# A wait of TensorE for its own count behind the turning of a pair's sums, in a two-layer graph network

### What is the reference?

```python
def reference(x, src, dst, ...):        # x: 6250 x 512 f32; src, dst: 100000 edges, sorted by dst
    # layer 0
    agg = segment_sum(x[src], dst, num_segments=N)
    h = (1.0 + eps) * x + agg
    h = relu(batch_norm(h @ W1 + b1, g1, be1))      # W1: 512 x 1024
    h = relu(batch_norm(h @ W2 + b2, g2, be2))      # W2: 1024 x 512
    x = layernorm(x + (x + h))
    # layer 1
    agg = segment_sum(x[src], dst, num_segments=n)
    h = where(indeg[:, None] > 0, agg, x)
    h = relu(h @ W.T + b)                           # W: 512 x 512
    h = batch_norm(h, gamma, beta)
    return layernorm(x + h)
```

### What does the change do?

`turn` is given the value `after`, and behind its last transpose TensorE waits until `turned` has reached it. `turned` starts at 1 and each turn adds 1, so `after`, which is v + 2 in turn v, is the value that this turn's own last transpose sets.

```diff
-                def turn(job, count, use, bank=None):
+                def turn(job, count, after, use, bank=None):
 
                     pe.wait_ge(lo_done, use[0])
                     for h in range(2):
@@ -901,6 +901,7 @@
                             last = nc.tensor.transpose(turn_ps[:, k // (z.KD // 2), at:at + z.NT],
                                                        sums[h][:, k * P:(k + 1) * P], m.ident[0:z.NT, 0:z.NT])
                     last.then_inc(turned, 1)
+                    pe.wait_ge(turned, after)
...
                         scatter(i, v, count, after, use, g, tiles(i, 0), 0,
-                                lambda: turn(v, count, use, pe.snap(cleared, min_val=1, max_val=2)))
+                                lambda: turn(v, count, after, use, pe.snap(cleared, min_val=1, max_val=2)))
...
-                turn(uses, count, [pe.snap(2 * uses + 1)])
+                turn(uses, count, after, [pe.snap(2 * uses + 1)])
```

### Where does the old version spend its time?

How to read it: one execution, slowest core, us unless ns; L and a number is a source line. 1 busy time by engine, 2 the same in 40 slices (tenths; PEclk the granted TensorE clock), 3 DMA queues, 4 the chain that set the end, 5 groups by cost and what they waited for, 6 DMA issues and landing times. The chain is left out here.

```text
span 2893.9 us, 36289 instructions
## 1 busy us (share of the span) xinstructions
PE 2360.4 (82%) x8463; PEld 1505.1 (52%) x8464; DVE 1534.1 (53%) x2581; ACT 847.6 (29%) x1476; POOL 1590.7 (55%) x1731
## 2 busy tenths in 40 slices
PE   3979887888888887999996487878798788888875
PEld 1545555555555554688886244444444444444454
DVE  4545645454544554643338555555555556554558
ACT  1322323232323222355546221111121222121226
POOL 5666666666666666300003466666666666666633
PEclk9989998999999999999997698998899999999997
DMA  6666666667676666433227666666666666666678
GB/s 225 207 204 206 209 202 210 203 205 214 194 217 196 214 201 210 140 121 99 85 71 239 197 185 192 184 186 181 190 191 188 190 181 189 187 193 187 192 185 271
DMA packets 165528, 545.44 MB, mean 188 GB/s; under 512 B 28979, under 2 KB 32906, under 8 KB 160722
## 3 DMA queue, kind: packets, MB, share of 16 engines
q0 software_dynamic: 125120, 410.09, 48.1%
q1 hardware_dynamic: 17608, 78.33, 8.9%
q10 hardware_dynamic: 22744, 56.47, 5.5%
HBM read 493.18 MB, written 51.60 MB: 188 GB/s over the span
## 5 line engine op out<-in xcount | busy, mean ns | idle before, releaser
L883 PE MATMUL psum<-ring,select 128*125 x2400 | 1255.2, 624 | 66.7 <-issue 60.0
L594 POOL DMA_INDIRECT ring<-x_in,src_t x782 | 773.2, 989 | 418.0 <-issue 217.9
L594 POOL DMA_INDIRECT ring<-x_d,src_t x782 | 758.2, 970 | 420.9 <-issue 215.7
L926 PE MATMUL psum<-sumsT,w_hi 128*128 128x500 f32 x1248 | 709.7, 584 | 185.6 <-DVE sumsT L719 78.9
L883 PEld LDWEIGHTS psum<-ring,select 128*125 128x125 f32 x2400 | 423.7, 196 | 286.2 <-issue 235.9
L1003 ACT ACTIVATE rows_hi<-ring 128x512 fp32r x606 | 354.5, 624 | 564.9 <-issue 333.9
L696 DVE TENSOR_TENSOR rows_lo<-ring,rows_hi 128x512 fp32r<-128x512 f32 x606 | 396.0, 688 | 168.1 <-issue 126.8
L926 PEld LDWEIGHTS psum<-sumsT,w_hi 128*128 128x128 f32 x1248 | 249.0, 199 | 384.8 <-issue 199.7
L866 PE MATMUL psum<-rows_hi,select_r 128*125 128x512 f32 x600 | 372.7, 621 | 56.6 <-issue 46.5
L926 PE MATMUL psum<-sumsT,w_lo 128*128 128x250 f32 x1248 | 360.1, 289 | 16.4 <-issue 16.1
L926 PEld LDWEIGHTS psum<-sumsT,w_lo 128*128 128x128 f32 x1248 | 251.4, 201 | 166.6 <-issue 154.5
(11 more groups left out here) (190 smaller groups left out, 2369.1 us busy)
## 6 DMA issues: line engine op xcount, KB each, us to landing
hidden_d<-of_layer ACTq DMA_DIRECT2D x50, 500.0 KB
act_f<-hidden_d SPq DMA_DIRECT2D x24, 1000.0 KB
ring<-x_in,src_t POOLq DMA_INDIRECT x782
ring<-x_d,src_t POOLq DMA_INDIRECT x782
sums<-x_in ACTq DMA_DIRECT2D x50, 250.0 KB
sums<-x_d ACTq DMA_DIRECT2D x50, 250.0 KB
rows_r<-x_in SPq DMA_DIRECT2D x6, 1120.0 KB
x_d<-rows_r SPq DMA_DIRECT2D x6, 1120.0 KB
```

The costliest lines, as they stand in the source:

```text
L594: nc.gpsimd.indirect_dma_start(slot(c % S), None, table, bass.IndirectOffsetOnAxis(ap=index_of(c), axis=0)).then_inc(gathered[c % S], 16)
L883: whole = nc.tensor.matmul(agg(h), select[h][:, WHOLE_AT.index(p), :], of_chunk(pe, first, place), start=False, stop=n + 1 == WINDOW, skip ...
L926: last = nc.tensor.matmul(out, w[:, k, o * P:(o + 1) * P], moving, start=part == 0, stop=part >= len(parts) - 2, skip_group_check=True)
```

### What were the times without the change?

| What | Value |
|---|---|
| Time, median of 3 runs (lowest to highest) | 2884.87 us (2882.44 to 2891.19) |
| The profiled execution's own time | 2895.68 us |
| Its span | 2893.9 us |
| Mean granted TensorE clock | 0.916 |
| TensorE matmul (PE) busy | 2360.4 us, 82% |
| VectorE (DVE) busy | 1534.1 us, 53% |
| ScalarE (ACT) busy | 847.6 us, 29% |
| GpSimd (POOL) busy | 1590.7 us, 55% |

### What was expected?

TensorE was taken to set the pace in the gather phases; 0.57 us in each of 52 turns gives 30 us, of which 40%, 12 us, remains: 2897 us, within 2882 to 2914 us.

### Did it help?

New time over old: 1.0143, so slower.

| | before | after |
|---|---|---|
| Time, median (lowest to highest) of 10 runs each, on one chip | 2886.35 us (2882.17 to 2891.19) | 2928.34 us (2907.24 to 2946.24) |
| Ratio to before, 95% interval | 1 | 1.0143 [1.0112, 1.0175] |
| The profiled execution's own time, and its span | 2895.68 us, 2893.9 us | 2941.64 us, 2939.9 us |
| Mean granted TensorE clock | 0.916 | 0.905 |
| TensorE matmul busy | 2360.4 us | 2369.8 us |

The account below looks back on a forecast made before the run.

Parts of the forecast that it names:

- TensorE sets the pace, and time added between chunks tends to stay: Gather phases: TensorE is busy 82% of the span, waiting 1.0 us for landed chunks, so added time tends to stay.
- the likeliest case: Whole kernel: slower by over 0.3%, chance 0.55; likeliest a small loss of 0.4%, at 2897 us.
- The chunk moves by 0.57 us in each turn, 30 us in 52: Behind each turn's transposes: the next chunk starts at 628.05 instead of 627.48, as late as ScalarE; 52 turns give 30 us.
- The delay disappears where TensorE later waits for VectorE's low part: Turned sums: readers are not delayed, so that wait absorbs the delay, 7 times in the window of some 19 pairs.
- Of 30 us, 12 us remain: Whole kernel: after absorption in later waits and unexplained gaps ahead of the product, 40% of the 30 us stays, 12 us.
- The way to the other side: Ahead of the product: instruction supply catches up, shortening part of 33.0 us issue gaps; about 2878 us; over 0.3% faster: 0.12.

### Why was the prediction wrong?

The main cause of the outcome: behind the eight transposes of a turn, TensorE's count reached its readers 2 to 19 us late in about half of the turns, before as after the change (195 us over 50 turns before, 207 us after). A late turn is one in which ScalarE, which reads on the same count, starts over 2 us behind the end of the transposes. Before, TensorE first did the seven or eight chunks between turn and product in that time, about 5 us of work; with the wait it stood still for 209 us directly behind the transposes, and the chunks came afterwards. Of that, 46 us reached the end of the profiled execution, and the median rose from 2886.35 to 2928.34 us, a ratio of 1.0143 [1.0112, 1.0175], where 2897 us within 2882 to 2914 us was forecast.

Point by point:

- **TensorE sets the pace, and time added between chunks tends to stay.** Borne out as far as the direction goes: the kernel became slower, by more than 0.3%, as the likeliest case said. But of 98 us of idle time added between turn and product, 58 us came back between product and the next turn.
- **The chunk moves by 0.57 us in each turn, 30 us in 52.** This is the step that failed. Its mechanism, a lost overlap, is there: in turns with a prompt count the chunk starts 0.28 us behind the transposes' end instead of 0.16 to 0.2 us ahead of it in layer 0 (0.44 to 0.5 us), and 0.06 us behind instead of 0.24 us ahead in layer 1 (0.30 us), so 52 such turns would have cost about 20 us before anything was absorbed. But the term was sized from one turn, at 625.90, in which ScalarE began 0.36 us behind the transposes. That turn came after TensorE had stood for 5 us, and turns straight after a stand are mostly prompt: over nine profiled executions, of this kernel and its variants, 11 of 113 in layer 0 were late, against 100 of the 112 others. The late kind, 25 of 50, had a mean of 7.5 us, and the same trace showed it: ScalarE at 493.08 for transposes that ended at 477.8.
- **The delay disappears where TensorE later waits for VectorE's low part.** The wait was real, 45.9 us in seven cases in the window from 200 to 1200 us (which holds 21 turns, where some 19 were estimated), but its reading was wrong. It was no slack for the chunk's delay: it was the end of the chain count, ScalarE, VectorE, product, and it was what was left of the late count after TensorE had run out of other work. Putting TensorE's stand ahead of the chunks lengthened the same stretch: a late turn's product began a median of 2.0 us behind ScalarE's start before, and 7.5 us behind it (4.7 to 9.1) after. Of the three places tried, the wait cost 42 us behind the transposes, 5 us three chunks later (ratio 1.0019 [0.9999, 1.0039]) and nothing that can be seen directly ahead of the product (0.9996 [0.9973, 1.0018]).
- **Of 30 us, 12 us remain.** Too small by three and a half times, because of the two points above. The share of 40% was a guess, from no row.
- **The way to the other side: the pause lets the issue gaps ahead of the product shrink.** They did, from 33.0 to 8.6 us in that window, and TensorE's unexplained gaps at all places there fell from 80.0 to 43.0 us. But 80.0 us of standing for the count came in their place, so the gain did not pay. Whether the pause itself let the instruction supply catch up is not shown.

What the runs settle: a wait instruction at that place costs nothing that can be seen when its count is long there (the count of the turn before: 0.999 [0.9962, 1.0018]), and no fixed cost per wait can make 42 us, since the same waits elsewhere cost 5 us or none. With the wait behind the transposes for the count of a chunk just ahead of them, the kernel took 0.25% [0.03, 0.46] more, and TensorE stood for over 2 us in seven turns. What they leave open: why the counts are late. Gathers that bring only a quarter of each row neither changed the time of the kernel before (1.0013 [0.9991, 1.0035]) nor made its counts more prompt (27 late turns, 284 us), and 56 more counts of TensorE per pair in layer 0 (28 in layer 1), raised by product matmuls and waited for by nobody, did not make it worse beyond its spread (27 late turns, 252 us; the other kernels had 20 to 28 and 145 to 284 us). Not tested is the number of gathers. Among turns straight ahead of which TensorE had not stood, in nine profiled executions, 162 of 197 were late where GpSimd's gathers filled over 70% of the time around the transposes, and 48 of 119 where they filled less. Nor is it shown whether recording the profile has a part in the lateness, as every execution here was recorded.

### What carries over to other kernels?

Before an engine is made to wait for its own count, read from the trace how late that count's other readers start, over all its occurrences and not in one: the late ones carry the cost. A wait late in the stream, behind work that does not need the result, may be free where the same wait directly behind the producer costs 1.4%, as here. And a wait ahead of a consumer that a trace puts down to the engine in between may be the remainder of a late count at the head of the chain; it is not slack in which new idle time can hide.

### What did the runs show of the hardware?

- TensorE's counts can lie far behind the matmul ends that the profile models: up to 15.3 us for `turned` in the kernel before and 18.7 us in the kernel after, while `hi_done` and `lo_done`, raised by ScalarE and VectorE, were recorded a median of 0.01 us behind theirs. When they come, several can come together, eight in 0.3 us at 493 in the kernel before.
- SyncE's steps that pass on the landings, usually 0.02 us, at times take 0.70 us, several in a row, as from 495 to 505 us in the kernel after (below: the count of steps, then ns at least, median and most). But such steps do not mark the late counts. Of the 127 steps of over 0.3 us in the kernel before, 16 lie between the transposes' end and ScalarE's start in a late turn, among 154 steps there (10%); elsewhere it is 111 of 1410 (8%). In the kernel after it is 20 of 171 (12%) and 63 of 1393 (5%).

```profile
L550 SPq EVENT_SEMAPHORE  x1564: 2/17/1396, 33.2 to 2831.4; - x196
```

- The Trainium skill, "TensorE: Matmul & The Clock Gate", The cost: per-tile semaphore tail, says, of matmuls packed into one array, that their increments serialize, and fits about 26 ns for each. At 493 us the recorded counts of TensorE do follow each other by 0.04 to 0.05 us, but during the hold-up ahead of it they lie 2.9 to 4.3 us apart (477.29, 481.53, 485.79, 488.66, 492.98). So something else than their number held them up, and the kernel with 56 more counts per pair in layer 0 (1.0024 [1.0007, 1.0042]) agrees.
- Nearly three quarters less gathered data, 113 MB for 410 MB on the gathers' queue, left the time where it was (1.0013 [0.9991, 1.0035]): the kernel is not bound by its gathers' bytes.
- TensorE's first whole chunk (two matmul passes) behind a stand of 15.3 us took 2.07 us, against 1.02 us in a running stream. The windows of the kernel after, ahead of the stand at 491 us, in it and behind it, show the granted clock (the column after the five engines' busy times) at its upper level, 2.4 GHz, and then near its lower one, 1.2 GHz:

```profile
484.00:490.00 6.00, 6.00 (x21) 3.35 (x19) 2.98 (x7) 1.62 (x3) 4.52 (x5) 1.00 0.73 212
492.00:506.00 14.00, 0.00 (x0) 0.00 (x0) 0.00 (x0) 0.00 (x0) 8.74 (x10) 0.58 0.72 216
506.00:512.00 6.00, 5.16 (x9) 2.77 (x10) 4.63 (x8) 4.24 (x8) 0.00 (x0) 0.55 0.16 51
```

  The mean over the execution fell from 0.916 to 0.905.
